# Causal scores without a mask product: a third key-row pattern, one more rounding on GpSimd, the start reordered and the loop written out

## The chip, the cores and the metric

The kernel runs on one core of one Trainium2 chip. The metric is the device time of one execution in microseconds; "before" is the median of three runs, 388.27 us (386.1 to 388.58). Lower is better. The profile is of one execution of its own.

## What is computed

The input x is (4, 512, 128) in float32. One attention block and one expert block, each with a layer norm ahead and a residual behind:

```python
q, k, v = xn @ Q_w + Q_b, xn @ K_w + K_b, xn @ V_w + V_b     # 16 heads of 64
logits = q @ k.T / sqrt(64)
logits = where(key > query, -100000.0, logits)               # causal
x = x + softmax(logits) @ v @ O_w + O_b
gate = top-2 of softmax(xn2 @ router_w.T), renormalised      # 8 experts
hidden = silu(h[..., :128]) * h[..., 128:]                   # h = xn2 @ up_proj
x = x + sum_e gate_e * (hidden_e @ down_proj_e)
```

## The kernel before

**Number format.** Float32 values are split into a high and a low float16 half, and a product is three matmuls (high by high, high by low, low by high). One engine writes the high half with a rounding copy, another the low half by subtraction.

**Items and steps.** An item is one pair of heads and one batch: 8 pairs by 4 batches, 32 items (`STEPS`), numbered 0 to 31. All engines run the same software pipeline, one step per item, each engine through its own hand-written order of calls; semaphores join them. In step s the projections of item s are made (`project`), the row maxima of item s-2 (`scores_n` on TensorE, `maxima` on VectorE), the transposed maxima of item s-3 (`max_rows`, `max_row`, `row`), the transposed scores and exponentials of item s-4 (`scores_t`, `expo`), the product with the values for item s-5 (`attend`), and normalisation and transposition of item s-6. The first six steps are one straight piece of code (`first_steps`, the fill, steps 0 to 5). Steps 6 to 29 are a hardware loop of six passes over four steps, and steps 30 to 37 are written out (the drain). After them comes the expert part. A step is told in the trace by the one matmul of `max_rows` on L1319; "T" below is its start.

**Causal scores.** `scores_t` works in eight pieces (a head and a block of 128 keys, table `ST`). In each, TensorE adds into one PSUM bank: the main product (L1352), a correction product of low key rows `KLO` with shifted query rows `QSH` over the 128 columns of the diagonal block (L1353), a product of the identity with a constant mask over the last 65 of these columns (L1354), and the correction for the columns right of the block (L1356). Rows 64 to 127 of `KLO` and `QSH` hold constants (`stair`, `hot`) that mask the first 63 columns: 64 rows, one of which carries the row maximum, so 63 are left, and the last 65 columns need the extra mask product.

**Exponentials and their halves.** ScalarE writes exp as float32 (`expo`, L683) into a ring of four buffers, in five groups per item. The high halves of groups 0, 1, 2 and 4 are written by ScalarE (`high`, L690), that of group 3 by VectorE (`high`, L1009, a CAST). GpSimd subtracts for the low halves (`low`, L503), five times per step; in the last four items VectorE takes groups 1 and 3. `attend` on TensorE waits for the last of them. ScalarE's next exponential into a buffer waits for the subtraction that frees it.

**Copies.** SyncE issues four DMAs per item that copy the halves of queries and keys into `stack` (`copies`, L363 and L364), and one that puts the row of maxima there (`row`, L352), which `scores_t` of the next step waits for. `constants` (L368) puts the constant rows into each of the four slots of `stack`, once, in the fill. SyncE's queue is in order. The weights of the output and expert part are loaded by `prepare` at steps 30 to 33 (L401, L404 twice, L407; 512 KB each).

**Start.** TensorE runs eight matmuls on constants (L1202) ahead of the first real ones. GpSimd builds the constant patterns and normalises batches 1 to 3.

**Step with a new pair of heads** (every fourth, s = 8, 12, ...): `pair_bias` on VectorE (L928) makes the bias that ScalarE needs for its first copy out of the projections (`halves_high`, L738).

## Time and profile before

| | us |
|---|---|
| median of three runs | 388.27 |
| the profiled execution's own time | 386.89 |
| its span, first to last instruction | 385.0 |
| TensorE busy | 357.8 |
| VectorE busy | 331.4 |
| ScalarE busy | 307.3 |
| GpSimd busy | 255.9 |

About 1.9 us of the profiled execution lie outside its span. PE is TensorE's matrix unit, DVE is VectorE, ACT is ScalarE, POOL is GpSimd, and SPq is SyncE's queue of DMA issues. The records of matmuls overlap, since each shows its full passage through the array; how fast they follow one another is read from the difference of their starts. In the rows of the trace the first number is the start in microseconds from the start of the span, the second the duration; in square brackets stands the idle time before an instruction and what ended it.

### The profile page before, as it was taken

How to read it: one execution, taken by the hardware profiler on the slowest of the kernel's cores; microseconds unless marked ns; L12 is line 12 of the kernel's file. 1: busy time of each engine (PE TensorE's matmuls, PEld its weight loads, DVE VectorE, ACT ScalarE, POOL GpSimd, SP SyncE). 2: the span in 40 equal slices, each digit the busy share in tenths (PEclk: the TensorE clock that was granted, in tenths of full speed). 3: DMA queues.
4: the chain of work that ended last, by engine and by line, in shares of the span. 5: the costliest groups of instructions: out<-in, count | busy, mean ns of one | idle time of the engine just before them, and what ended most of it. 6: DMA issues, size and time to landing. Idle time of an engine off the chain costs nothing. (4 is left out here: it accounts for less than half of the span.)

```text
span 385.0 us, 14385 instructions
## 1 busy us (share of the span) xinstructions
PE 357.8 (93%) x4921; PEld 269.6 (70%) x4921; DVE 331.4 (86%) x1232; ACT 307.3 (80%) x612; POOL 255.9 (66%) x231
## 2 busy tenths in 40 slices
PE   5677799999999999999999999998989999999994
PEld 1344477778777788777877778876789985566663
DVE  4788889999999999999999999999798579578567
ACT  3676788999889899899988989987893638978882
POOL 5663577677677677776767767774582228789993
PEclk9599999999999999999999999999899999999999
DMA  8678444554335543355433554558200000010010
GB/s 201 128 164 183 106 100 90 108 126 95 82 82 112 122 94 82 83 106 122 99 82 82 107 122 99 136 141 230 80 3 4 2 3 0 3 30 11 18 30 28
DMA packets 42722, 33.63 MB, mean 87 GB/s; under 512 B 9248, under 2 KB 42176, under 8 KB 42688
## 3 DMA queue, kind: packets, MB, share of 16 engines
q1 hardware_dynamic: 42144, 33.06, 38.1%
q8 instruction: 20, 0.33, 0.4%
q10 hardware_dynamic: 544, 0.13, 0.2%
q14 instruction: 14, 0.11, 0.1%
HBM read 5.85 MB, written 1.05 MB: 18 GB/s over the span
## 5 line engine op out<-in xcount | busy, mean ns | idle before, releaser
L503 POOL TENSOR_TENSOR arena<-arena 128x512 f16<-128x512 f32 x152 | 178.8, 1185 | 84.4 <-ACT arena L690 73.8
L1189 PE MATMUL bank<-arena 128*128 128x128 f16 (+3 forms) x520 | 115.0, 256 | 6.1 <-DVE arena L847 2.4
L1001 DVE CUSTOM_DVE_ANT_0 arena<-bank,arena 128x128 bf16<-128x128 f32 (+3 forms) x256 | 117.4, 487 | 2.6 <-issue 2.0
L1190 PE MATMUL bank<-arena 128*128 128x128 f16 (+3 forms) x520 | 116.0, 256 | 0.0
L1191 PE MATMUL bank<-arena 128*128 128x128 f16 (+3 forms) x520 | 114.4, 256 | 0.0
L683 ACT ACTIVATE arena<-bank 128x512 f32<-128x512 f32 x160 | 95.2, 596 | 19.9 <-PE bank L1356 18.6
L690 ACT ACTIVATE arena<-arena 128x512 f16<-128x512 f32 x128 | 81.2, 635 | 0.1
L1352 PE MATMUL bank<-arena 128*128 128x128 f16 (+3 forms) x256 | 76.4, 301 | 2.6 <-DMA arena<-arena 1.9
L1385 PE MATMUL bank<-arena 128*128 128x65 f16 x640 | 64.5, 194 | 1.1 <-issue 1.1
L1189 PEld LDWEIGHTS bank<-arena 128*128 128x128 f16 (+1 forms) x520 | 50.9, 98 | 20.3 <-issue 4.1
L1386 PE MATMUL bank<-arena 128*128 128x64 f16 x640 | 64.5, 193 | 0.0
L1387 PE MATMUL bank<-arena 128*128 128x65 f16 x640 | 64.3, 193 | 0.0
L1369 PE MATMUL bank<-arena 128*128 128x128 f16 (+3 forms) x256 | 61.1, 302 | 2.1 <-DMA arena<-arena 1.3
L1191 PEld LDWEIGHTS bank<-arena 128*128 128x128 f16 (+1 forms) x520 | 50.9, 98 | 14.2
L1385 PEld LDWEIGHTS bank<-arena 128*128 128x128 f16 x640 | 58.7, 97 | 1.6 <-issue 1.3
L1386 PEld LDWEIGHTS bank<-arena 128*128 128x128 f16 x640 | 58.6, 98 | 0.3
L1387 PEld LDWEIGHTS bank<-arena 128*128 128x128 f16 x640 | 58.7, 97 | 0.0
L1190 PEld LDWEIGHTS bank<-arena 128*128 128x128 f16 (+1 forms) x520 | 50.9, 98 | 10.2 <-issue 0.3
L738 ACT ACTIVATE arena<-bank,arena 128x512 f16<-128x512 f32 x64 | 43.9, 688 | 15.7 <-PE bank L1191 8.0
L1353 PE MATMUL bank<-arena 128*128 128x128 f16 x256 | 56.0, 219 | 0.0
L1356 PE MATMUL bank<-arena 65*128 65x384 f16 (+1 forms) x192 | 53.0, 276 | 0.0
L1017 DVE SCALAR_TENSOR_TENSOR arena<-bank,arena 128x512 f16<-128x512 f32 x64 | 47.8, 747 | 3.2 <-ACT arena L738 3.1
(112 smaller groups left out, 671.5 us busy)
## 6 DMA issues: line engine op xcount, KB each, us to landing
arena<-arena SPq DMA_DIRECT2D x64, 256.0 KB, 3.6
arena<-arena SPq DMA_DIRECT2D x72, 128.0 KB, 3.6
arena<-in_L_attn_x_dram SPq DMA_DIRECT2D x4, 256.0 KB, 3.4
arena<-in_L_ffn_up_proj_dram SPq DMA_DIRECT2D x2, 512.0 KB, 6.1
out_dram<-arena SPq DMA_DIRECT2D x8, 128.0 KB, 1.9
arena<-arena SPq DMA_DIRECT2D x32, 2.0 KB
arena<-in_L_attn_O_w_dram SPq DMA_DIRECT2D x1, 512.0 KB, 6.5
arena<-in_L_ffn_down_proj_dram SPq DMA_DIRECT2D x1, 512.0 KB, 5.3
```

Source lines behind the costliest of these rows:

```text
L503: g.tensor_tensor(Pl[:, n[1] % 2, u, :], P32[:, (5 * n[1] + u) % 4, :], Ph[:, n[1] % 2, u, :], ALU.subtract).then_inc(pl_done, 1)
L683: a.activation(P32[:, idx % 4, :], st_b[idx % 2][:, :], ACT.Exp, scale=1.0 / SC).then_inc(exp_done, 1)
L690: a.activation(Ph[:, m[1] % 2, u, :], P32[:, idx % 4, :], ACT.Identity).then_inc(pha_done, 1)
L1001: v.tensor_tensor_reduce(junk[:, idx % 2, first:first + n], sn_b[idx % 2][:, first:first + n], mask[:, S - n:S], -1.0 / SC, 3e38, ALU.add, ...
L1189: pe.matmul(dst, ah, bh, start=first, stop=False)
L1190: pe.matmul(dst, ah, bl, start=False, stop=False)
L1191: return pe.matmul(dst, al, bh, start=False, stop=last)
L1352: pe.matmul(dst, st[:, KHI, keys], st[:, QHL, rows], start=True, stop=False)
L1369: mm = pe.matmul(sn_b[idx % 2][:, first:first + P * (i + 1)], st[:, QHL, P * i:P * i + P], st[:, KHI, 0:P * (i + 1)], start=True, stop=True)
L1385: pe.matmul(dst, ph, vh, start=(j == 0), stop=False)
L1386: pe.matmul(dst[:, 0:DH], ph, vl, start=False, stop=False)
L1387: mm = pe.matmul(dst, pl, vh, start=False, stop=(j == i))
```

## The change

1. In `scores_t` the diagonal block is done by two correction products, the first 63 columns with `KLO`, the last 65 with a second copy of the same low key rows, `KLB`, whose constant rows hold another staircase (`stair_b`); `hot` has a second diagonal for it. The product with the mask is gone, and so is `mask_t`.
2. `KLB` costs two more DMAs per item in `copies`, one more in each call of `constants`, and a semaphore `klb_in` for which `scores_t` and the second `halves_low` wait. GpSimd builds one more pattern.
3. Per head and key block one entry is left unmasked (key 127 of a block for query 126). GpSimd sets it to zero afterwards, in both halves of the exponentials, with three small AFFINE_SELECTs per item (`last_masked`); `attend` waits for the third.
4. The high half of group 3 is written by GpSimd (`high`), no more by VectorE.
5. The loop is written out: `pipeline` runs all steps after the fill as straight code.
6. The fill is reordered on every engine. More matmuls on constants run at the start (ten, two and eight in place of eight). The first weights are loaded by SyncE, half of the first copies and the first three `row` DMAs are issued by ScalarE.
7. `prepare` on SyncE loads the later weights at steps 10 to 13. The load of x for the residual stays at step 33.

```diff
@@ pipeline
             first(*FIRST)
-            with eng.Fori(1, PAIRS - 1) as k:
-                for c in range(STORE - B, STORE):
-                    step((k, c))
-            for c in range(STORE - B, STORE + B):
+            for n in range(STORE, STEPS + STORE):
                 if between:
-                    between(B * (PAIRS - 1) + c)
-                step((PAIRS - 1, c))
+                    between(n)
...
@@ SyncE: copies, constants, first_steps, prepare
-                for h in range(2):
+                for h in range(1 if number(s) == 0 else 2):
                     own = slice(DH * h, DH * h + DH)
-                    sp.dma_start(stack[0:DH, r, :, h, :], halves[own, p, :, :]).then_inc(dup_done[p], 16)
+                    sp.dma_start(stack[0:DH, r, 0:4, h, :], halves[own, p, :, :]).then_inc(dup_done[p], 16)
                     sp.dma_start(stack[DH:P, r, 1:3, h, :], halves[own, p, 1:4:2, :]).then_inc(dup_done[p], 16)
+                for h in range(2):
+                    sp.dma_start(stack[0:DH, r, KLB, h, :], halves[DH * h:DH * h + DH, p, 0, :]).then_inc(klb_in[p], 16)
-                for kind, pattern in ((KLO, stair), (QSH, hot)):
+                for kind, pattern in ((KLO, stair), (QSH, hot), (KLB, stair_b)):
                 copies(n1)
                 constants(1)
-                row(n0)
                 copies(n2)
                 constants(2)
                 copies(n3)
-                row(n1)
                 constants(3)
-                row(n2)
                 copies(n4)
                 copies(n5)
-                c0 = STEPS - 2
+                c0 = 10
@@ GpSimd
+            def high(n, u):
+                pool.wait_ge(exp_done, count(n, 5, u + 1))
+                g.tensor_copy(Ph[:, n[1] % 2, u, :], P32[:, (5 * n[1] + u) % 4, :]).then_inc(phd_done, 1)
+            def last_masked(n, groups):
...
+                low_wait(pool, n, groups[-1])
...
+                for us, at_q in cells:
+                    part = Phl[:, :, n[1] % 2, us, at_q]
+                    g.affine_select(out=part, in_=part, compare_op=ALU.is_ge, fill=0.0, base=P - 2,
+                                    pattern=[[0, k] for k in part.shape[1:]], channel_multiplier=-1).then_inc(fix_done, 1)
             def step(s):
                 m, n = minus(s, EXP), minus(s, EXP + 1)
+                if live(n):
+                    high(n, 3)
                 low(n, 3)
+                last_masked(n, range(4))
                 low(n, 4)
+                last_masked(n, [4])
                 for u in range(3):
                     low(m, u)
@@ VectorE
                 if i == 0:
                     wait(dve, dup_done[r], halfcount(s, 64, 0))
+                else:
+                    wait(dve, klb_in[r], halfcount(s, 32, 0))
...
-                if live(n):
-                    high(n, 3)
@@ TensorE
-            for i in range(8):
-                pe.matmul(bank[7][:, :], identb, mask, start=True, stop=True)
+            warm(10)
             x_transposed(0)
...
+            warm(2)
...
                 values(n0)
+                warm(8)
                 x_transposed(1)
...
-                    pe.matmul(dst[:, 0:P], st[:, KLO, keys], st[:, QSH, keys], start=False, stop=False)
-                    mm = pe.matmul(dst[:, MROWS:P], identb, mask_t[:, MROWS:P], start=False, stop=(j == QT - 1))
+                    left, right = slice(P * j, P * j + MROWS), slice(P * j + MROWS, P * j + P)
+                    pe.matmul(dst[:, 0:MROWS], st[:, KLO, keys], st[:, QSH, left], start=False, stop=False)
+                    mm = pe.matmul(dst[:, MROWS:P], st[:, KLB, keys], st[:, QSH, right], start=False, stop=(j == QT - 1))
...
@@ attend
-                for u in (PL_DVE[-1:] if shared(m) else []) + [4]:
-                    low_wait(pe, m, u)
+                pe.wait_ge(fix_done, count(m, 3, 3))
```

On TensorE, in the middle of the pipeline, one group of `scores_t` with two pieces, before:

```order
L1352 MATMUL bank<-arena 128x384
L1353 MATMUL bank<-arena 128x128
L1354 MATMUL bank<-arena 128x65
L1356 MATMUL bank<-arena 128x256
L1352 MATMUL bank<-arena 128x128
L1353 MATMUL bank<-arena 128x128
L1354 MATMUL bank<-arena 128x65
```

and now:

```order
L1401 MATMUL bank<-arena 128x384
L1403 MATMUL bank<-arena 128x63
L1404 MATMUL bank<-arena 128x65
L1406 MATMUL bank<-arena 128x256
L1401 MATMUL bank<-arena 128x128
L1403 MATMUL bank<-arena 128x63
L1404 MATMUL bank<-arena 128x65
```

The number of matmuls stays; the second of each piece has 63 columns in place of 128.

On GpSimd, one step of the pipeline inside the loop, before (the five subtractions are L503; REGISTER_ALU rows are the loop's bookkeeping):

```order
L503 TENSOR_TENSOR arena<-arena 128x512
L290 REGISTER_ALU
L503 TENSOR_TENSOR arena<-arena 128x512
L290 REGISTER_ALU
L503 TENSOR_TENSOR arena<-arena 128x512 x3
```

and now (L513 is the rounding copy, L533 the subtraction, L524 the zeroing):

```order
L513 CAST arena<-arena 128x512
L533 TENSOR_TENSOR arena<-arena 128x512
L524 AFFINE_SELECT arena<-arena 128x2x4
L524 AFFINE_SELECT arena<-arena 128x2x2
L533 TENSOR_TENSOR arena<-arena 128x512
L524 AFFINE_SELECT arena<-arena 128x2x2
L533 TENSOR_TENSOR arena<-arena 128x512 x3
```

Four instructions are new, three of them ahead of the subtraction for group 4 and one behind it.

On SyncE, where the later weights are loaded, before (steps 31 to 33: `row`, four copies, a weight load, `row`, two loads, `row`):

```order
L352 DMA arena<-arena 1x8x128
L363 DMA arena<-arena 64x4x512
L364 DMA arena<-arena 64x2x512
L363 DMA arena<-arena 64x4x512
L364 DMA arena<-arena 64x2x512
L404 DMA arena<-in_L_ffn_up_proj_dram 128x4x256
L352 DMA arena<-arena 1x8x128
L407 DMA arena<-in_L_ffn_down_proj_dram 128x8x128
L412 DMA arena<-in_L_attn_x_dram 128x16x128
L352 DMA arena<-arena 1x8x128
```

and now, at steps 10 and 11 (L359 is `row`, L370 and L371 the copies, L373 the copies into `KLB`):

```order
L359 DMA arena<-arena 1x8x128
L370 DMA arena<-arena 64x4x512
L371 DMA arena<-arena 64x2x512
L370 DMA arena<-arena 64x4x512
L371 DMA arena<-arena 64x2x512
L373 DMA arena<-arena 64x512 x2
L410 DMA arena<-in_L_ffn_up_proj_dram 128x4x256
L359 DMA arena<-arena 1x8x128
```

The `row` that follows a weight load now stands behind six copies and the load, in the middle of the pipeline.

## Rows read from the trace of the kernel before

**Rows 1.** Windows (start:end, length): PE, PEld, DVE, ACT, POOL busy (instructions), PE clock, DMA share, GB/s
```profile
9.90:20.10 10.20, 7.06 (x33) 3.79 (x32) 7.49 (x28) 7.10 (x11) 7.27 (x8) 0.50 0.64 132
...
49.91:258.76 208.85, 207.57 (x3147) 162.24 (x3146) 198.39 (x793) 187.66 (x365) 149.41 (x131) 1.00 0.47 104
...
270.00:272.00 2.00, 2.00 (x12) 1.35 (x10) 1.15 (x4) 2.00 (x4) 0.83 (x1) 0.50 0.87 246
```

**Rows 2.** Timeline of PE: start, duration; step starts (L1319) and matmuls between
```profile
49.91 0.27 PE L1319 MATMUL bank<-arena 128*8 128x128 f32 x1
...
154.45 0.27 PE L1319 MATMUL bank<-arena 128*8 128x128 f32 x1
...
156.95 0.22 PE L1353 MATMUL bank<-arena 128*128 128x128 f16 x1
157.01 0.19 PE L1354 MATMUL bank<-arena 128*128 128x65 bf16 x1
157.04 0.22 PE L1189 MATMUL bank<-arena 128*128 x1
...
159.61 0.19 PE L1385 MATMUL bank<-arena 128*128 128x65 f16 x1
...
162.37 0.27 PE L1319 MATMUL bank<-arena 128*8 128x128 f32 x1
...
170.68 0.27 PE L1319 MATMUL bank<-arena 128*8 128x128 f32 x1
```

**Rows 3.** Waits from 60 to 235 us: total, times, longest
```profile
ACT arena L738 <- DVE arena L928: 4.3, 6, 0.7
```

**Rows 4.** Timeline of POOL over one step
```profile
153.08 2.27 POOL L503 TENSOR_TENSOR arena<-arena 128x512 f16<-128x512 f32 x2 [0.60 <-ACT arena L690]
155.72 1.16 POOL L503 TENSOR_TENSOR arena<-arena 128x512 f16<-128x512 f32 x1 [0.36 <-DVE arena L1009]
157.80 1.16 POOL L503 TENSOR_TENSOR arena<-arena 128x512 f16<-128x512 f32 x1 [0.93 <-ACT arena L690]
159.29 1.16 POOL L503 TENSOR_TENSOR arena<-arena 128x512 f16<-128x512 f32 x1 [0.34 <-ACT arena L690]
...
160.99 2.28 POOL L503 TENSOR_TENSOR arena<-arena 128x512 f16<-128x512 f32 x2 [0.54 <-ACT arena L690]
```

**Rows 5.** Groups of DVE's and POOL's instructions: count, busy us, mean ns
```profile
L1009 DVE CAST arena<-arena 128x512 f16<-128x512 f32 x32 | 19.4, 606 | 0.0
...
L453 POOL TENSOR_SCALAR_AFFINE_SELECT arena<-arena 64x512 f16<-64x512 f16 x1 | 0.6, 641 | 0.1
...
L436 POOL TENSOR_SCALAR_AFFINE_SELECT arena<-arena 128x128 f32<-128x128 f32 x1 | 0.3, 294 | 0.2 <-POOL arena L434 0.2
...
L444 POOL CAST arena<-arena 128x128 bf16<-128x128 f32 x1 | 0.3, 287 | 0.1
```

**Rows 6.** Timeline of SyncE's queue: copies (L363), constants (L368), rows of maxima (L352)
```profile
12.96 0.74 SPq L363 DMA_DIRECT2D arena<-arena  x1
...
21.11 0.59 SPq L363 DMA_DIRECT2D arena<-arena  x1
...
24.09 1.92 SPq L368 DMA_DIRECT2D arena<-arena  x2
...
165.40 1.14 SPq L352 DMA_DIRECT2D arena<-arena  x1
...
263.10 0.70 SPq L352 DMA_DIRECT2D arena<-arena  x1
```

**Rows 7.** The page's DMA issues: number, KB each, median us from issue to landing
```profile
arena<-arena SPq DMA_DIRECT2D x64, 256.0 KB, 3.6
```

**Rows 8.** Timeline of PE in steps 33 and 34
```profile
265.61 0.27 PE L1319 MATMUL bank<-arena 128*8 128x128 f32 x1
...
267.80 0.39 PE L1352 MATMUL bank<-arena 128*128 128x512 f16 x1 [1.92 <-DMA arena<-arena]
...
275.76 0.28 PE L1319 MATMUL bank<-arena 128*8 128x128 f32 x1
```

More of the change, by code:

```diff
@@ L904, in first_steps @@
                 maxima(n2, 3)
-                high(n0, 3)
                 maxima(n2, 4)
@@ L1200, in _, with warm @@
             pe.wait_ge(const_done, 1)
-            for i in range(8):
-                pe.matmul(bank[7][:, :], identb, mask, start=True, stop=True)
+            def warm(n):
+                for i in range(n):
+                    pe.matmul(bank[7][:, :], identb, mask, start=True, stop=True)
+            warm(10)
             x_transposed(0)
```

146 lines of the change are left out of this document (87 added, 59 removed).

## The prediction

> **What bounds the kernel now.** I read the windows first, to see which engine is full in which stretch; then the starts of the steps on PE; then the waits; then GpSimd's timeline, because the change gives that engine work.
>
> From step 6 to the end of step 31 (49.91 to 258.76, 26 steps) PE is busy 207.57 of 208.85 us at a granted clock of 1.00, that is 2.4 GHz [rows 1]. An ordinary step takes 162.37 - 154.45 = 7.92 us, a step with a new pair of heads 170.68 - 162.37 = 8.31 [rows 2]. DVE comes next with 198.39, GpSimd has 149.41 [rows 1]. So TensorE's columns set the pace here. The extra time of the pair steps has a cause in the waits: six times ScalarE stands for the bias of L928, up to 0.7 us [rows 3]. The whole stretch is 208.85 - 26 x 7.92 = 2.9 us over ordinary steps; six pair steps are 6 x 0.39 = 2.3 of it, and 0.6 is left for six entries of the loop.
>
> Outside this stretch PE waits. In the fill it is busy 7.06 of 10.20 us between 9.9 and 20.1, at the clock's lower level of 1.2 GHz [rows 1]. Step 33 takes 275.76 - 265.61 = 10.15 us; in it PE stands 1.92 us for a DMA, the row of maxima [rows 8], which was issued at 263.10 right behind a weight load [rows 6], and afterwards the clock is down to 0.50 [rows 1].
>
> **The change part by part**, against the profiled execution's 386.89 us.
>
> *Columns.* A 128-column matmul (156.95) is followed after 0.06 us, a 65-column one (157.01) after 0.03 [rows 2]. Each of eight pieces per item loses 65 columns: 65 / 2.4 GHz = 0.027 us, 0.22 per step. PE is full, so this is on the path: an ordinary step becomes 7.70. The second weight load of a piece was the identity and is now `KLB`; both are 128 columns, nothing changes. In the attention product every matmul of 64 or 65 columns has its own 128-column load, and L1354 has one too, and 0.03 holds nevertheless, so I exclude a floor above 0.03.
>
> The Trainium skill, "TensorE: Matmul & The Clock Gate", section Back-to-back issue gap, says that the spacing of load-and-multiply pairs is set by both and measures about 81 ns for 128 columns. By that the shorter matmul might save nothing, and the sum would lose 5.7 us. The trace disagrees at 0.06 and 0.03 us.
>
> *Pair steps and loop entries.* VectorE loses the CAST that stands ahead of `pair_bias`, 0.606 us on the mean [rows 5]. That is more than the 0.39 that PE loses, so the bias comes early enough and the pair steps become ordinary. The register work and the branch of the loop go too. Together 2.9 us over the stretch. So 26 steps of 7.70 are 200.2, a gain of 8.6 us.
>
> *GpSimd's new work.* This costs nothing only while it fits in idle time. Before, GpSimd's step has five subtractions at 2.28 / 2 = 1.14 us, 5.7 in all, and idle pieces of 0.36, 0.93, 0.34 and 0.54 [rows 4]. A CAST of 128 elements takes 0.287, a select 0.294 for 128 and 0.641 for 512, so 0.9 ns per element [rows 5]. The CAST of 512 is then 0.287 + 384 x 0.0009 = 0.64; below it can't be less than 0.29, above it is bounded by the two-input subtraction, 1.14. A select on 4 or 8 elements is 0.294 - 0.11 = 0.18; I take 0.19, between the bounds of nothing and 0.29.
>
> Follow one step by offsets from T = 154.45. The last subtraction of the item ahead ends at 155.35, T + 0.9; ScalarE gates it (the engine idled for L690), so with shorter steps it falls at about T + 1.05. Then the CAST, the subtraction of group 3 and two selects: 1.05 + 0.64 + 1.14 + 0.38 and 0.2 for the engine's waits on itself = T + 3.4. The subtraction of group 4 began at 157.80, T + 3.35, because it waited for ScalarE [rows 4]. So the new work ends just as its successor could start. That ends at T + 4.55, the third select at T + 4.85. `attend` began at 159.61, T + 5.16 [rows 2], and will want to begin 0.19 earlier, seven of eight pieces of `scores_t` being ahead of it: T + 4.97. A margin of 0.1 us. In a formula: with c for the CAST and three selects, the step grows by (c - 1.4) / 2, if positive; c is 0.64 + 0.57 = 1.2. What is queued behind `attend` on PE is the rest of the step, so such a stall costs its full length, 26 times.
>
> The Trainium skill, "GPSIMD Engine Reference", section Elementwise — side-by-side cycle accounting, gives 769 ns for a 512-element loop at its best; by that c is 1.34, still under 1.4. No run here shows such a CAST yet.
>
> *SyncE's queue in the pipeline.* Two more DMAs per step ahead of `row`. Four copies take 24.09 - 21.11 = 2.98 us to issue [rows 6], so 0.7 each and 1.4 more: `row`, issued at 165.40 (T + 3.0 for T = 162.37), moves to T + 4.4 and is wanted at T + 7.70 + 0.75. A transfer of copies lands 3.6 us after its issue [rows 7], which gives T + 8.0: hidden by 0.4. At steps 10 to 13 a load of 512 KB stands ahead of it as well. Step 32 shows the price before: `row` issued at 263.10 was there at 267.8, 4.7 us later [rows 6, 8]. With the load's issue `row` goes out at T + 5.6 and lands at about T + 8.7 to T + 10.3, against a want at T + 8.45: 0.2 to 1.8 us per load. Since in steps 30 and 31 such loads made no stall, I take the low end, 0.3 each, 1.2 in all; the other end is 7.
>
> *Drain.* Without those loads step 33 loses its wait of 1.92 and the half-speed stretch behind it: 10.15 becomes about 6.7, a gain of 3.4. Steps 32 to 35 have fewer columns as well, -0.4 where PE is full. The zeroing makes the last attention products later; 0.4 against me.
>
> *Fill.* Copies for item 1 were issued from 21.11, for item 0 from 12.96 [rows 6]. The new order takes the waits for maxima out of SyncE's queue, but that queue then issues per item four copies (2.98), two `KLB` copies (1.4) and three constants (3 x 0.96, from 1.92 for two [rows 6]): 7.26 us. From 12.6: half the copies 1.35, `KLB` 1.4, constants 2.9, a weight load 0.6, and item 1 starts at 18.8. Items 2, 3 and 4 start at 26.1, 33.3 and 40.6; item 4's last copy goes out 2.3 later and lands 3.6 after that, 46.5. Its scores open step 6, which began at 49.91 [rows 2]. Step 6 starts at about 46.9: a gain of 3.0. Bounds: if the clock stays at 0.50 between 9.9 and 20.1, the eight added matmuls cost 8 x 0.43 = 3.4 us there and item 1 starts 3 us later, a gain of 0; if the queue is quicker, 5.
>
> Sum: 386.9 - 8.6 - 3.4 - 0.4 - 3.0 + 1.2 + 0.4 = 373.1. I say 373.5, since the profiled execution is 1.4 us below the median of the runs and half of that may be in it.
>
> **The rivals.**
>
> *A, GpSimd late.* `attend` waits for the third select. For it: a margin of only 0.1 us. Against it: the small selects should be short. With the CAST at 1.14 and selects at 0.29, c is 2.0 and each step grows 0.3: 26 x 0.3 = 8, giving 381.5.
>
> *B, DMA late.* The loads at steps 10 to 13 cost 1 us each, and the fill gains nothing: +3 and +3, giving 379.5.
>
> *C, columns don't pay.* A matmul of 63 columns follows as slowly as one of 128 did. Against it stands the 0.03. It gives 373.5 + 5.7 = 379.
>
> *D, slower: GpSimd becomes the bound.* If a select on a strided handful costs as much as the large one, 0.64, then its cycle is 5.7 + 0.3 + 1.14 + 3 x 0.64 = 9.1 us per step and every engine follows: 26 x (9.1 - 7.7) = 36, giving 409. It decides, against about 5 us won elsewhere, once the cycle is over 8.2, that is c over 2.2.
>
> **How the numbers follow.** Forecast 0.54 (its own range 370.5 to 377), A 0.20, B 0.14, C 0.05, D 0.07. About 1% is what a measurement of this kernel tells from no change, and that lies at 384.4 and 392.2. A reaches past 384.4 in its worse third, so faster has 0.87, within 1% 0.07, slower 0.06. The range 369.5 to 382 holds the forecast, B, C and most of A; D and the worst of A are left out.
>
> **What would show each step.** The L1367 starts (`max_rows` now) 7.70 apart and no longer step at a new pair: columns and pair steps right. The 63-column matmuls 0.03 apart. GpSimd's CAST about 0.64 and selects about 0.19; PE's first attention matmul with no idle time ahead, else A. PE at L1401 idle for a DMA in steps 10 to 14 means B. Step 6 starting at 46.9, and the clock between 9.9 and 20.1, test the fill; step 33 at 6.7 the drain. The forecast is wrong if a step is over 7.9.

## The result, and the profile after

| | before | after |
|---|---|---|
| median of 20 runs each on one chip, us | 386.89 (385.73 to 391.49) | 383.86 (382.16 to 386.36) |
| the profiled execution's own time | 386.89 | 386.06 |
| its span | 385.0 | 384.0 |

The ratio is 0.9919 with a 95% interval of 0.9895 to 0.9942: the change gains 3 us, 0.8%. The prediction said 373.5, a range of 369.5 to 382.0, and 0.87 for faster by over 1%. The time is outside the range and within 1%. The profiled execution lies 2.2 us above the median of its kernel; the section on the fill shows what kind of thing that is.

The span divides at the starts of steps (in the second column those of [rows 2] and [rows 8]):

| stretch | before | predicted | after | best version (below) |
|---|---|---|---|---|
| start to step 6 | 49.91 | 46.9 | 51.45 | 48.44 |
| steps 6 to 31 | 208.85 | 201.5 | 205.52 | 202.54 |
| step 32 | 6.85 | 6.85 | 7.35 | 7.48 |
| step 33 | 10.15 | 6.7 | 7.50 | 7.54 |
| step 34 to the end | 109.24 | 109.2 | 112.18 | 109.20 |

Every stretch missed, all in one direction. Windows of the kernel after, with the columns of [rows 1] (start:end, length, PE, PEld, DVE, ACT, POOL busy, PE clock, DMA share, GB/s):

```profile
9.90:20.10 10.20, 7.23 (x38) 3.25 (x36) 8.62 (x33) 5.95 (x12) 6.82 (x7) 1.00 0.70 143
29.00:33.00 4.00, 4.00 (x16) 1.83 (x17) 3.18 (x13) 1.26 (x3) 1.63 (x1) 0.57 0.92 199
39.00:43.00 4.00, 4.00 (x26) 2.44 (x27) 3.06 (x12) 2.76 (x6) 1.77 (x3) 0.57 0.80 183
51.45:256.97 205.52, 203.71 (x3147) 157.29 (x3146) 188.06 (x767) 185.82 (x365) 180.48 (x235) 1.00 0.57 129
276.00:284.00 8.00, 6.53 (x107) 5.67 (x108) 6.75 (x9) 4.86 (x10) 6.56 (x6) 0.79 0.01 2
```

The clock column, at the lower level throughout 9.9 to 20.1 before [rows 1], now reads 1.00 there, but it falls in three other places. In the middle PE is still full; GpSimd went from 149.41 busy us [rows 1] to 180.48.

**An ordinary step**, the one that starts at 155.25; ahead of each row stand start and duration. First PE (L1367 opens a step, L1468 are the transposes, the old L1419 of the kernel before), then ScalarE and VectorE between them (L787 is `halves_high`, L1061 `halves_low`, L1049 `maxima`), then GpSimd:

```profile
155.25 0.27 PE L1367 MATMUL bank<-arena 128*8 128x128 f32 x1
...
158.91 0.19 PE L1403 MATMUL bank<-arena 128*128 128x63 f16 x1
158.94 0.20 PE L1404 MATMUL bank<-arena 128*128 128x65 f16 x1
158.98 0.33 PE L1406 MATMUL bank<-arena 65*128 65x384 f16 x1
159.21 0.52 PE L1468 MATMUL bank<-arena 128*128 128x128 f32 x3
...
163.06 0.27 PE L1367 MATMUL bank<-arena 128*8 128x128 f32 x1
```

```profile
156.21 0.69 ACT L787 ACTIVATE arena<-bank,arena 128x512 f16<-128x512 f32 x1 [0.23 <-PE bank L1233]
...
157.00 0.75 DVE L1061 SCALAR_TENSOR_TENSOR arena<-bank,arena 128x512 f16<-128x512 f32 x1 [0.56 <-ACT arena L787]
157.67 0.55 DVE L1049 CUSTOM_DVE_ANT_0 arena<-bank,arena 128x384 bf16<-128x384 f32 x1
...
158.36 0.75 DVE L1061 SCALAR_TENSOR_TENSOR arena<-bank,arena 128x512 f16<-128x512 f32 x1
```

```profile
156.10 0.61 POOL L513 CAST arena<-arena 128x512 f16<-128x512 f32 x1
...
158.02 0.42 POOL L524 TENSOR_SCALAR_AFFINE_SELECT arena<-arena 128x8 f16<-128x8 f16 x2
...
159.82 0.22 POOL L524 TENSOR_SCALAR_AFFINE_SELECT arena<-arena 128x4 f16<-128x4 f16 x1
```

The step takes 7.81 us (before 7.92 [rows 2], predicted 7.70). GpSimd is in time: its third select ends at 160.04, `attend` starts at 160.35. The other two show a chain. The first projection ends, ScalarE copies (156.21), VectorE subtracts (157.00, after standing 0.56), then takes the maxima, then subtracts again (158.36 to 159.11), and 0.10 later TensorE starts the transposes, which wait for that. The row ahead of them (158.98, 384 columns, 0.16 at the full clock) would have let them start at 159.14, so TensorE stands 0.07 here. The transposes stand at T + 3.96; before it was T + 3.94. So the four shortened pieces ahead of them saved nothing, and only the four behind them count.

The pieces themselves save less than their columns. On the mean of all pieces between 60 and 250 us, from the start of a piece's second matmul to the start of what follows its third, 0.086 us before and 0.068 now: the second is followed after 0.028 in place of 0.056, but the third, of 65 columns, after 0.035 in place of 0.029 where the correction product follows. Why the third takes longer is open; its weights are now `KLB` and no more the identity.

**The other waits of PE** from step 6 to 300 us, after, but for one of 0.23: two in the steps with the early loads, three in the end.

```profile
92.16 0.39 PE L1401 MATMUL bank<-arena 128*128 128x512 f16 x1 [0.55 <-DMA arena<-arena]
...
109.20 0.39 PE L1401 MATMUL bank<-arena 128*128 128x512 f16 x1 [1.27 <-DMA arena<-arena]
...
261.59 0.20 PE L1434 MATMUL bank<-arena 128*128 128x65 f16 x1 [0.55 <-POOL arena L524]
...
271.82 0.27 PE L1367 MATMUL bank<-arena 128*8 128x128 f32 x1 [0.94 <-DVE arena L1049]
...
277.47 0.20 PE L1434 MATMUL bank<-arena 128*128 128x65 f16 x1 [2.61 <-POOL arena L524]
```

### The profile page after: what moved, and what is told of

It is laid out like the page before. It is cut to its first block and busy times, and to the rows that moved or that the text cites. A ratio compares the mean times of both kernels' runs of the same rounds, so it can differ in the third digit from the quotient of the medians.

```text
span 384.0 us, 13493 instructions
## 1 busy us (share of the span) xinstructions
PE 357.1 (93%) x4933; PEld 265.1 (69%) x4933; DVE 321.1 (84%) x1200; ACT 305.0 (79%) x612; POOL 298.1 (78%) x362
## 5 line engine op out<-in xcount | busy, mean ns | idle before, releaser
L533 POOL TENSOR_TENSOR arena<-arena 128x512 f16<-128x512 f32 x152 | 175.4, 1162 | 28.9 <-ACT arena L739 23.1
L1049 DVE CUSTOM_DVE_ANT_0 arena<-bank,arena 128x128 bf16<-128x128 f32 (+3 forms) x256 | 117.4, 487 | 6.3 <-issue 5.6
L1231 PE MATMUL bank<-arena 128*128 128x128 f16 (+2 forms) x520 | 113.7, 255 | 2.4 <-DVE arena L1190 1.1
L1232 PE MATMUL bank<-arena 128*128 128x128 f16 (+2 forms) x520 | 115.0, 255 | 0.0
L1233 PE MATMUL bank<-arena 128*128 128x128 f16 (+2 forms) x520 | 113.5, 255 | 0.0
L1401 PE MATMUL bank<-arena 128*128 128x128 f16 (+3 forms) x256 | 76.6, 304 | 2.7 <-DMA arena<-arena 1.8
L1434 PE MATMUL bank<-arena 128*128 128x65 f16 x640 | 65.2, 195 | 3.2 <-POOL arena L524 3.2
L1419 PE MATMUL bank<-arena 128*128 128x128 f16 (+3 forms) x256 | 61.3, 303 | 6.1 <-DMA arena<-arena 4.3
L1436 PE MATMUL bank<-arena 128*128 128x65 f16 x640 | 65.2, 194 | 0.0
L1434 PEld LDWEIGHTS bank<-arena 128*128 128x128 f16 x640 | 59.1, 98 | 3.7 <-POOL arena L524 3.4
L1231 PEld LDWEIGHTS bank<-arena 128*128 128x128 f16 x520 | 50.5, 98 | 14.7 <-POOL arena L557 1.4
L1233 PEld LDWEIGHTS bank<-arena 128*128 128x128 f16 x520 | 50.5, 98 | 14.3
L1435 PEld LDWEIGHTS bank<-arena 128*128 128x128 f16 x640 | 59.0, 99 | 0.3
L1436 PEld LDWEIGHTS bank<-arena 128*128 128x128 f16 x640 | 59.1, 98 | 0.0
L1061 DVE SCALAR_TENSOR_TENSOR arena<-bank,arena 128x512 f16<-128x512 f32 x64 | 47.8, 749 | 13.4 <-ACT arena L787 13.3
L1232 PEld LDWEIGHTS bank<-arena 128*128 128x128 f16 x520 | 50.5, 98 | 9.9
L787 ACT ACTIVATE arena<-bank,arena 128x512 f16<-128x512 f32 x64 | 43.9, 687 | 11.6 <-PE bank L1233 4.7
L1404 PE MATMUL bank<-arena 128*128 128x65 f16 x256 | 50.5, 197 | 0.0
```

What stands on the lines that cost most here:

```text
L533: g.tensor_tensor(Pl[:, n[1] % 2, u, :], P32[:, (5 * n[1] + u) % 4, :], Ph[:, n[1] % 2, u, :], ALU.subtract).then_inc(pl_done, 1)
L1049: v.tensor_tensor_reduce(junk[:, idx % 2, first:first + n], sn_b[idx % 2][:, first:first + n], mask[:, S - n:S], -1.0 / SC, 3e38, ALU.add, ...
L1231: pe.matmul(dst, ah, bh, start=first, stop=False)
L1232: pe.matmul(dst, ah, bl, start=False, stop=False)
L1233: return pe.matmul(dst, al, bh, start=False, stop=last)
L1401: pe.matmul(dst, st[:, KHI, keys], st[:, QHL, rows], start=True, stop=False)
```

## The experiments

Times of stretches come from the profile of each run, medians and ratios from its timed runs; the ratio is always to the kernel before on the same chip. All edits but that of `e5_only_unrolled` are to the changed kernel.

### The chain beside TensorE

```diff
@@ VectorE, step (e1_halves_first)
-                if live(w):
-                    maxima(w, 1)
                 if live(s):
                     halves_low(s, 1)
+                if live(w):
+                    maxima(w, 1)
@@ VectorE, maxima (added in e9_no_self_wait)
-                wait(dve, max_done, count(m, 8, ([0] + SN_CUM)[g]))
-                v.memset(dummy[:, 3:4], 0.0)
+                wait(dve, max_done, count(m, 8, ([0, 0] + SN_CUM)[g]))
+                v.memset(dummy[:, 3 + idx % 2:4 + idx % 2], 0.0)
```

> The changed kernel with two calls of VectorE's step exchanged: halves_low(s, 1) ahead of maxima(w, 1). Theory, a chain beside TensorE: in an ordinary step of 7.81 us the first projection ends at T + 0.96, ScalarE's halves_high runs 0.7, VectorE's halves_low(s, 0) 0.75, maxima(w, 1) 0.69, halves_low(s, 1) 0.75, and the transposes start 0.05 to 0.1 us after that; so seven of the eight shortened pieces save nothing. With maxima(w, 1) out of this chain the transposes start at T + 3.88 or earlier and the step takes 7.70 to 7.74: 26 steps, 2 to 3 us less than the changed kernel. Rival, TensorE itself (a pair of weight load and matmul has a pace of its own that fewer columns don't shorten): the step stays at 7.81 and nothing changes. Second rival: maxima(w, 1), now later, makes scores_n(w, 3) wait, and the step is longer than 7.81.

Measured: 387.16 us, ratio 1.003 (0.9996 to 1.0065), slower than the changed kernel. The ordinary step is 7.88, not 7.7. Its rows, PE and then VectorE:

```profile
177.58 0.27 PE L1367 MATMUL bank<-arena 128*8 128x128 f32 x1
...
181.48 0.38 PE L1468 MATMUL bank<-arena 128*128 128x128 f32 x2
...
185.46 0.27 PE L1367 MATMUL bank<-arena 128*8 128x128 f32 x1
```

```profile
181.78 0.08 DVE L1049 DVE_READ_ACCUMULATOR2_ANT arena<- 128x1 f32 x1
182.00 0.06 DVE L1046 MEMSET arena<- 128x1 f32 x1
...
185.32 0.08 DVE L1049 DVE_READ_ACCUMULATOR2_ANT arena<- 128x1 f32 x1
```

The first half of the theory holds: the transposes start at T + 3.90 and not 3.96. But VectorE now takes two groups of maxima one behind the other and stands 0.14 between them (181.86 to 182.00) for its own semaphore; its last maximum is written at 185.40, and `max_rows` starts 0.06 later. So the expected size was wrong because the exchange made a second chain, VectorE's own, which ends at 7.88, 0.14 above the 7.74 of TensorE's own work. The step is longer, as the second rival said, but by another wait than its own. The expectation also had seven pieces saving nothing where the rows have four. The pair steps were 8.32 again, though the CAST is gone from VectorE here too.

> The exchange of the first run (halves_low(s, 1) ahead of maxima(w, 1)) once more, and VectorE's maxima no longer wait for its own previous group (a second cell for the small memset makes that allowed). In the first run the transposes started at T + 3.90 instead of 3.96, but two groups of maxima stood side by side with 0.22 between them, the last group ended at T + 7.74, and max_rows stood for it until T + 7.88 where TensorE's own work ended at 7.74. Theory (VectorE's last maxima are the second chain): without the 0.22 the step is 7.72 to 7.76; pair steps 7.9 to 8.1; steps 6 to 31 take 202.5 to 204 with the waits for the loads, against 205.5. Rival (VectorE waits for TensorE's scores there, not for itself): the step stays at 7.88.

Measured: 382.44 us, ratio 0.989 (0.9831 to 0.9948). The ordinary step is 7.74, a pair step 7.77, one step (16) 8.32; steps 6 to 31 take 204.19 with 2.2 us of it at the loads. The rival is out. Both chains are gone, and 7.74 is what TensorE itself needs: in the first run, too, its own work of a step ended at T + 7.74. So the 520 columns that were taken out are worth at most 0.18 us per step, 0.022 per piece, where the prediction had 0.027. The pieces themselves, at 0.018 each, make 0.15 of it, and 0.01 is the loop (`e5_only_unrolled` has 7.91). Of the 0.18 the changed kernel gets 0.11.

### The mask product, and the loop

```diff
@@ e2_old_mask: TensorE, scores_t; with it KLB, stair_b, the selects and GpSimd's CAST go, VectorE's CAST returns
-                    pe.matmul(dst[:, 0:MROWS], st[:, KLO, keys], st[:, QSH, left], start=False, stop=False)
-                    mm = pe.matmul(dst[:, MROWS:P], st[:, KLB, keys], st[:, QSH, right], start=False, stop=(j == QT - 1))
+                    pe.matmul(dst[:, 0:P], st[:, KLO, keys], st[:, QSH, keys], start=False, stop=False)
+                    mm = pe.matmul(dst[:, MROWS:P], identb, mask_t[:, MROWS:P], start=False, stop=(j == QT - 1))
```

> The changed kernel with the mask product of before (128 columns of KLO and 65 of the identity with mask_t), so without KLB, its copies and constants, the selects, and with the CAST back on VectorE. What is left of the change is the fill's order, the unrolled loop and the early loads. Theory (the mask part gives 0.11 per step and costs elsewhere): ordinary steps 7.92, pair steps 7.92 too; steps 11 and 13 without a wait of over 0.3 us for the row, because SyncE has 1.4 us less to issue per step; step 6 at 48 to 49.5 instead of 51.45; from step 34 on 109 to 110 us instead of 112.2. Together 3 to 6 us faster than the changed kernel. Rival (the mask part is what gained): slower than the changed kernel by 3 to 6 us, near the kernel before.

Measured: 381.64 us, ratio 0.9874 (0.9832 to 0.9915). Steps 6 to 31 take 207.16, without any wait at the loads; ordinary steps 7.91, pair steps 8.15 (expected 7.92); step 6 at 48.58; from step 34 on 109.28. The first theory holds but for the pair steps. In this kernel the new mask with all that belongs to it saves 3.6 us in the steps (2.6 of it 0.10 in each of 26, about 1 in the pair steps), gives 2.0 back at the loads, 0.5 in step 32 and 2.9 at the end, and has 0.2 in step 33. So the change's main part loses 1.6 us by these profiles without the fill, and 2.2 by the medians (381.64 against 383.86, though the intervals of the ratios overlap). This kernel's fill, with two constants per item and no `KLB` copies, has step 6 no earlier than the quicker fills below.

> The kernel before with one part of the change: its loop written out, nothing else. The prediction gave the loop 2.9 us over the steps 6 to 31: pair steps 8.31 become 7.92 (6 x 0.39) and 0.6 for entries. The run with the old mask product had pair steps of 8.15, so a second theory says that most of a pair step's surplus is the CAST on VectorE ahead of the bias and only 0.16 the loop: then the pair steps here are 8.15, the steps of 8.01 become 7.92, and steps 6 to 31 take 207.2 instead of 208.9: 1.7 us. Fill and the last steps stay as before.

The edit is the change's own to `pipeline`, on the kernel before. Measured: 385.75 us, ratio 0.9966 (0.9933 to 0.9998). Steps 6 to 31 take 207.09 with pair steps of 8.14: 1.8 us, as the second theory had it. Of the 0.39 of a pair step 0.17 is the loop; 0.23 is left here and 0.05 in the changed kernel, so about 0.18 goes with the mask part, in which the CAST leaves VectorE. That it is the CAST is argued and not shown: no run moved it alone in these steps. The other expectation failed: with the fill of before, unchanged, step 6 starts at 52.06 and not at 49.91, and step 33 takes 8.37 and not 10.15. The kernel before, then, varies in its fill as well.

### The loads at steps 10 to 13

```diff
@@ e4_loads_behind: SyncE, step
                 if live(s):
                     copies(s)
+                if number(s) < STEPS:
+                    prepare(number(s))
```

> The changed kernel with the four loads of steps 10 to 13 issued behind row and copies of their step, not ahead of them. Theory (the load stands ahead of the row of maxima in SyncE's queue and delays it): the waits of TensorE at steps 11 and 13 (0.55 and 1.27) go, these four steps take 31.3 us instead of 33.3, 2 us less. Rival (the DMA engines themselves are full while 512 KB move, share 0.79): the waits move a step on, to copies or row of the next step, and no more than 0.7 us is won.

Measured: 384.29 us, ratio 0.9945 (0.9907 to 0.9983). The waits move on and do not shrink:

```profile
97.55 0.39 PE L1403 MATMUL bank<-arena 128*128 128x512 f16 x1 [0.62 <-DMA arena<-arena]
...
106.68 0.39 PE L1403 MATMUL bank<-arena 128*128 128x512 f16 x1 [1.28 <-DMA arena<-arena]
...
123.06 0.39 PE L1403 MATMUL bank<-arena 128*128 128x512 f16 x1 [0.72 <-DMA arena<-arena]
```

In all 2.6 us of waiting against 1.8. But the edit does not test what it was made for. In both kernels a load is issued right behind the copies of one step and right ahead of the next `row`; it only goes out one step later. SyncE's queue in the changed kernel and then in this run:

```profile
95.69 0.59 SPq L410 DMA_DIRECT2D arena<-in_L_ffn_up_proj_dram  x1
96.32 0.71 SPq L359 DMA_DIRECT2D arena<-arena  x1
```

```profile
101.02 0.59 SPq L412 DMA_DIRECT2D arena<-in_L_ffn_up_proj_dram  x1
101.65 0.71 SPq L359 DMA_DIRECT2D arena<-arena  x1
```

So it leaves the place in the queue open. With the old mask product, and so 128 KB less to copy and 1.4 us less to issue per step, the same loads at the same place cost nothing (`e2_old_mask`), which doesn't tell the two apart either. Halving the loads does, below.

### The end

```diff
@@ e3_no_selects_end
-                if not live(n):
+                if not live(n) or shared(n):
                     return
...
-                pe.wait_ge(fix_done, count(m, 3, 3))
+                if shared(m):
+                    for u in (PL_DVE[-1], 4):
+                        low_wait(pe, m, u)
+                else:
+                    pe.wait_ge(fix_done, count(m, 3, 3))
```

> The changed kernel without the selects for the last four items (the shared ones); attend waits there for the subtractions of group 3 and 4 as before, and in these items one entry per block is not zeroed, so that part of the computation is left out. Theory (the selects behind VectorE's subtraction, and stretched beside its long weight operations, make the end late): the wait of 2.6 us ahead of the attention product at 277.5 goes, from step 34 on it takes 109 to 110 us instead of 112.2, step 32 loses its wait of 0.55: 3 us less in all. Rival (the CAST on GpSimd, or the steps' order, is what delays): the wait stays over 1.5 us and the end gains under 1.

Measured: 380.44 us, ratio 0.9854 (0.9808 to 0.9899). From step 34 on it takes 108.92, and of the 2.6 us wait 1.11 is left, with no releaser in the profile; the kernel before has such a wait of 1.15 in the same place. Step 32 stays at 7.35: its wait belongs to item 27, which still has its selects. How they come to be late in the changed kernel, GpSimd and then VectorE:

```profile
272.39 0.61 POOL L513 CAST arena<-arena 128x512 f16<-128x512 f32 x1
273.80 1.34 POOL L524 TENSOR_SCALAR_AFFINE_SELECT arena<-arena 128x8 f16<-128x8 f16 x2 [0.80 <-DVE arena L1014]
275.11 1.15 POOL L533 TENSOR_TENSOR arena<-arena 128x512 f16<-128x512 f32 x1
276.33 1.08 POOL L524 TENSOR_SCALAR_AFFINE_SELECT arena<-arena 128x4 f16<-128x4 f16 x1
...
282.03 2.41 POOL L524 TENSOR_SCALAR_AFFINE_SELECT arena<-arena 128x8 f16<-128x8 f16 x2 [1.36 <-DVE arena L1014]
```

```profile
273.03 0.69 DVE L1014 TENSOR_TENSOR arena<-arena 128x512 f16<-128x512 f32 x1 [0.24 <-POOL arena L513]
273.64 1.22 DVE L990 SCALAR_TENSOR_TENSOR arena<-arena 128x1024 f16<-128x1024 f32 x1
275.15 2.18 DVE L990 SCALAR_TENSOR_TENSOR arena<-arena 128x1024 f16<-128x1024 f32 x1 [0.30 <-ACT arena L722]
...
281.87 2.29 DVE L1006 TENSOR_TENSOR arena<-arena 128x2048 f32<-128x2048 f32 x1
```

GpSimd rounds, VectorE subtracts, and GpSimd may then zero: two hand-overs. Two selects that take 0.42 in the middle of the kernel take 1.34 beside L990 and 2.41 beside L1006, a third 1.08 for 0.22, and each ends within 0.3 us of the end of a VectorE instruction. The Trainium skill, "SBUF — State Buffer", section SBUF: two separate sides, says that a VectorE instruction with two inputs in SBUF and a GpSimd instruction that reads SBUF exclude each other for the whole of the instruction. These rows agree: L990 and L1006 have two such inputs, and the selects read SBUF. An estimate from the rows: without the stretches (1.34 - 0.42 and 1.08 - 0.22, 1.8 in all) the wait of 2.61 would be 0.8, below the 1.15 of the kernel before, so at this place they are enough to explain the loss.

```diff
@@ e11_end_on_dve: VectorE, step (GpSimd's high(n, 3) only where not shared(n), and one more wait ahead of its first selects)
                 if live(n) and shared(n):
+                    dve.wait_ge(exp_done, count(n, 5, 4))
+                    wait(dve, av_mm, count(n, 2, -2))
+                    v.tensor_copy(Ph[:, n[1] % 2, 3, :], P32[:, (5 * n[1] + 3) % 4, :]).then_inc(phd_done, 1)
                     dve.wait_ge(phd_done, count(n, 1, 1))
                     low(n, 3)
-                fill(s)
+                if number(s) == STEPS + 5:
+                    fill(s)
...
                 if live(w):
                     maxima(w, 4)
+                if number(s) != STEPS + 5:
+                    fill(s)
```

> The changed kernel with two things moved at the end alone (last four items): the CAST of group 3 back on VectorE, right ahead of its subtraction, and VectorE's long weight operations (fill) at the end of their step instead of ahead of the maxima. All of the computation is there. Theory (GpSimd's selects come late because they wait for a hand-over GpSimd to VectorE to GpSimd and are then stretched beside the long operations): steps from 34 on take 109.5 to 110.5 us where the run without selects had 108.9 and the changed kernel 110.7 to 112.6. Rival (the selects cost this whatever stands beside them): no gain, over 110.7.

Measured: 384.06 us, ratio 0.9955 (0.9921 to 0.9989); from step 34 on 112.30. No gain, as the rival had it, though the selects are short again but for the last (1.15 at 290.67, TensorE stands 1.43 behind it). Elsewhere it is now VectorE that is late with the normalisation (L1080):

```profile
274.88 3.32 DVE L992 SCALAR_TENSOR_TENSOR arena<-arena 128x1024 f16<-128x1024 f32 x2
278.12 0.24 DVE L1080 RECIPROCAL arena<-bank 128x4 f32<-128x4 f32 x2
```

```profile
280.29 0.42 POOL L526 TENSOR_SCALAR_AFFINE_SELECT arena<-arena 128x8 f16<-128x8 f16 x2 [3.17 <-DVE arena L1016]
```

So the long operations cost something wherever they stand in these steps. The run changed two things at once and can't tell what the hand-over alone costs.

### The fill

The profiles of eight kernels with nearly the same fill (e6 differs in its constants, e9 and e12 in a wait of VectorE) fall in two groups. Where the first transposes (L1239) take 1.11 or 1.12 us, step 6 starts at 51.45, 51.95 and 49.59 (after, e6, e9); where they take 0.66, it starts at 48.13, 48.38, 48.97, 48.69 and 48.44 (e1, e3, e4, e11, e12). The kernel's profile after is of the first group:

```profile
8.24 1.11 PE L1239 MATMUL bank<-arena 128*128 128x128 f32 x4 [0.68 <-DVE arena L884]
...
10.35 0.63 PE L1357 MATMUL bank<-arena 128*128 128x512 f16 x1
10.78 0.63 PE L1358 MATMUL bank<-arena 128*128 128x512 f16 x1
```

Until 12.06 us matmuls of 512 columns follow one another after 0.43 us, as at 1.2 GHz, and from there on after 0.22, although the clock column reads 1.00 from 8 to 29 us; of the two the rows are followed here. The first copies go out at 14.21 us, where the profile of e3 has 13.07. Later the column shows the lower level for 3.4 us in e9 and in each of the five quicker fills, and for 6.8 us in the other two, which have the latest step 6. So the fill of nearly the same program varies by 3 to 4 us between executions, and goes with the pace of the matmuls. The fill of the kernel before does too: 49.91 with 10.2 us at the lower level, 52.06 with 13.7 (e5).

```diff
@@ e6_constants_early: SyncE, first_steps
+                sp.wait_ge(const_done, 2)
+                constants(0)
+                constants(1)
                 copies(n0)
-                sp.wait_ge(const_done, 2)
-                constants(0)
+                constants(2)
                 load_w(2)
                 copies(n1)
-                constants(1)
+                constants(3)
                 copies(n2)
-                constants(2)
                 copies(n3)
-                constants(3)
                 copies(n4)
```

> The changed kernel with SyncE's constants issued earlier: for two buffers ahead of copies(n0), for the third behind it, for the fourth behind copies(n1). The same bytes move. Theory Q (SyncE's queue paces the fill: nine issues of 0.65 to 1 us per item): copies(n2) goes out 1 to 2 us earlier, copies(n3) and copies(n4) 3 to 4, and step 6 starts at 45.5 to 46.5 where the runs with the same fill had 48.1 to 49.0 in undisturbed executions. Rival E (the 16 DMA engines, share 0.8 to 1.1 between 8 and 43 us, pace it): step 6 stays within 0.7 of 48.4, the copies' way to landing grows instead. Rival C (PE, ScalarE and VectorE pace it): the queue then waits for lo_done, and step 6 gains about 1.

Measured: 385.61 us, ratio 0.9952 (0.991 to 0.9993); step 6 at 51.95, in the first group like the profile after with 51.45. The queue stands empty ahead of two items:

```profile
31.29 1.84 SPq L373 DMA_DIRECT2D arena<-arena  x2
34.98 0.62 SPq L370 DMA_DIRECT2D arena<-arena  x1
...
37.98 1.87 SPq L373 DMA_DIRECT2D arena<-arena  x2
43.59 0.62 SPq L370 DMA_DIRECT2D arena<-arena  x1
```

It waits 1.9 and 3.7 us for `lo_done`. So in this execution Q, the prediction's own picture of the fill, does not set step 6; the engines ahead of the copies do. For the quicker fills it is less clear. In e3 item 4's data are ready at 39.99 and its copies go out at 41.66, behind a full queue; yet TensorE waits for no DMA between 28 us and step 6 there. And in e2, whose queue stands empty ahead of every item, step 6 comes at 48.58, no earlier. Both speak against Q there as well, without a run that tests it alone. Between C and E the run does not decide, since the DMA share was 1.09 to 1.33 until 29 us.

```diff
@@ e8_setup_later: GpSimd
             pool.wait_ge(ident_done, 9)
+            pool.wait_ge(ln_done, QT)
             g.affine_select(out=stair[DH:P] ...
@@ e7_no_warm: TensorE
-            warm(2)
...
-                warm(8)
```

> The changed kernel with GpSimd's selects that make the staircases held back until VectorE has normalised the first tiles. In the profile of the changed kernel VectorE's four operations L884 take 2.06 us beside these selects, against 1.11 before. Theory P (the two engines hold each other up): L884 takes 1.1 us again, the first transposes start at 7.3 to 7.6 instead of 8.24, copies(n0) go out 0.6 to 0.9 earlier, and step 6 comes 0.5 to 1 us earlier. Rival (L884 is slow for another reason, or GpSimd's later end delays its own normalise(1)): the transposes stay at 8.24, or item 1 is later and step 6 gains nothing.

Measured: 384.24 us, ratio 0.9929 (0.9894 to 0.9965). Half right: VectorE's L884 takes 1.11 and no more 2.06 us, the first projection starts at 9.10 instead of 9.6 to 10.35, but item 1's transposes are at 14.66 instead of 14.33, as they wait for GpSimd's `normalise(1)`, and step 6 comes at 49.37. The four transposes took 1.06 us here, so this fill is not of the quicker ones either. The clean pair is e13 against e12 below, both quick: 48.33 against 48.44. What VectorE wins, GpSimd loses.

> The changed kernel without the ten matmuls that only keep TensorE awake in the fill (two ahead of the first projection, eight behind the first values). The prediction costed these eight at 3.4 us if the clock stood at its lower level and at nothing else. In the six profiles with this fill the first projection came at 10.35 us where the clock had just fallen and 0.8 to 1.1 us earlier where it had not, and step 6 at 51.5, 52.0 and 49.6 as against 48.1, 48.4, 49.0 and 48.7. Theory W (they hold the first projection up by 0.4 to 0.9 and the second transposes not at all): step 6 0.5 to 1 us earlier. Rival K (without them the clock is at 1.2 GHz for much of 9 to 24 us, as in the kernel before): the first projections take 0.43 per matmul instead of 0.21, and step 6 is no earlier, or later by up to 1.5.

Measured: 384.23 us, ratio 0.9915 (0.9882 to 0.9949), equal to the changed kernel; step 6 at 50.45. The clock:

```profile
8.00:12.50 4.50, 3.62 (x16) 1.80 (x17) 3.33 (x16) 2.05 (x6) 2.25 (x5) 0.74 1.07 199
...
17.00:24.00 7.00, 5.87 (x27) 3.32 (x27) 5.51 (x21) 5.08 (x8) 5.42 (x6) 0.51 1.08 231
```

Theory W is out: the first projection starts at 9.58 us, as in e3 (9.59) with the ten matmuls. The clock falls for much of 10 to 24 us, as rival K says, and step 6 is 1.5 to 2.3 us later than in the quicker fills. The medians don't show this difference (384.23 against 383.86), so what the ten matmuls are worth stays open.

### Three mends together

```diff
@@ e12_three_mended, beside the two edits of e9_no_self_wait and the waits of e3_no_selects_end
@@ SyncE, prepare: each load in two halves, at steps 10 to 17 (the output weights as example)
+                i, j = (c - c0) // 2, (c - c0) % 2
+                if i == 0:
+                    a = slice(PAIRS // 2 * j, PAIRS // 2 * (j + 1))
+                    sp.dma_start(oraw.rearrange("p (a m) -> p a m", a=PAIRS)[:, a, :], ...
@@ TensorE, scores_t
+                    if shared(m):
+                        pe.matmul(dst[:, P - 2:P - 1], mask[:, S - P:S], identb[:, P - 2:P - 1], start=False, stop=False)
@@ e13_and_two_more: the wait of e8_setup_later, and TensorE's step
-                if live(v):
-                    values(v)
                 if live(w):
                     scores_n(w, 2)
+                if live(v):
+                    values(v)
```

> The changed kernel with three mends. First, the exchange and the freed maxima of the run before (ordinary step 7.74). Second, the four loads of 512 KB in halves, one half at each of steps 10 to 17: if a load's 2.6 us of all DMA engines is what makes the row or the copies late, halves are hidden and the waits of 0.6 to 1.3 us go (2 to 3 us less); if it is the place in the queue, eight small waits of 0.3 or more stand there instead. Third, the last four items without selects; the entry that is left is masked by one more matmul of one column per block (eight per item, an estimated 0.03 to 0.06 us each, from the 65-column matmuls 0.03 apart), so that all is computed: from step 34 on 109 to 109.5 instead of 110.7 to 112.6, step 32 without its wait of 0.55. Together 203.9 - 2.5 = 201.5 for the steps 6 to 31, and 376 to 377.5 us in all, faster than both kernels. If one mend gives nothing, its stretch shows it: 8.4 to 9.1 at a load, 7.35 at step 32, or 111 for the end.

Measured: 377.33 us (376.97 to 378.37), ratio 0.9753 (0.9711 to 0.9794): 9.2 us faster than before, and with all of the computation in it. Ordinary steps 7.74; steps 10 to 15 with a load have 7.74 to 7.77, step 17 waits 0.35 us for a DMA and takes 8.26, step 16 takes 8.32 as in e9; from step 34 on 109.20. This settles the loads: each half stands ahead of its `row` in the queue with the same 0.59 us of issue as a whole load, now eight times and not four, and yet TensorE waits 0.35 us for DMAs in all where e9, with the same steps and whole loads, waits 1.79. It is the 512 KB at once, and not the place in the queue, that costs. Step 32 takes 7.48, since its wait (0.51 for L527) is item 27's. The one-column matmuls (L1407):

```profile
267.65 0.17 PE L1407 MATMUL bank<-arena 128*128 128x1 bf16 x1
267.68 0.19 PE L1408 MATMUL bank<-arena 128*128 128x63 f16 x1
```

> The kernel with the three mends and two more: GpSimd's selects in the setup held back as in the run of that name, and on TensorE scores_n(w, 2) ahead of values(v), so that values no longer stands 0.03 to 0.05 us for halves_low(s, 0). Theory: ordinary steps 7.71, 0.8 us less over 26 steps; step 6 0.5 to 1 earlier; 374.5 to 376.5 us. Rival: values_high, now 0.22 later, holds ScalarE's expo and scores_t up, and the steps stay at 7.74 or grow.

Measured: 378.21 us, ratio 0.9768 (0.9727 to 0.9809). The ordinary step stays at 7.74 and step 6 comes at 48.33 against 48.44: neither addition gives anything. Steps 17 and 18 wait 0.33 and 0.67 us for a DMA (step 18 takes 8.58), so halves are not quite free: 1.0 us in this profile, 0.35 in that of e12.

## Why the prediction was wrong, step by step

**Columns** (0.22 per step, 5.7 us): the mechanism was right, the term mis-sized twice. A step of TensorE alone falls by 0.18 (7.92 to 7.74): "nothing changes" did not hold for the third matmul of a piece, which is now followed after 0.035 and not 0.029. And of the 0.18 the changed kernel gets only 0.11, 2.9 us over the stretch, because "PE is full, so this is on the path" was not true of the whole step: the transposes hung on a chain of ScalarE and VectorE that ended 0.10 us ahead of them, hidden behind a busy share of 99%. In the kernel before, it had just as little to spare. e9 shows the rest of the gain to be there.

**The pace of pairs** (rival C, "columns don't pay", 379): wrong as a mechanism. A matmul of 63 columns is followed after 0.03, one of 128 after 0.06. The Trainium skill's 81 ns for 128 columns ("TensorE: Matmul & The Clock Gate", section Back-to-back issue gap) is not seen in this kernel: before 0.06, after 0.03 for 63 columns.

**Pair steps and loop entries** (2.9 us): 2.5 came. By e5 1.5 to 1.8 of it is the loop; the rest went with the mask part, and e2 points to the CAST without showing it alone.

**GpSimd's work** (hidden, CAST 0.64, selects 0.19 each, third select at T + 4.85): right in the middle of the kernel, with 0.61, 0.21, and T + 4.79; `attend` started 0.3 later. Rivals A and D did not occur there. The Trainium skill's 769 ns ("GPSIMD Engine Reference", section Elementwise — side-by-side cycle accounting) was too long for this CAST. The failure is in "the zeroing makes the last attention products later; 0.4 against me": it was 2.6 us at one place, 1.5 more than the kernel before stands there. The term was taken from the selects' time when GpSimd is alone, while the end has long VectorE operations beside it. e3's end, without the selects, is 3.3 us shorter than that of the profile after. Part of this is the clock: the same end took 110.70 us in e4 (clock 1.00 from 276 to 284 us, as in e3) and 112.76 in e8 (0.64 there). At the same clock, e4 against e3, it is 1.8.

**The loads** (1.2, up to 7): 2.0 in this profile and 1.4 to 2.2 in the others with whole loads in the same steps. The working had the row late both by the load's issue and by its own way to landing, and took the low end because steps 30 and 31 had shown no stall. e12 excludes the issue as the cause; the size of the transfer is what costs, 0.35 to 1.0 us of waiting in halves (e12, e13) in place of 1.8. That `KLB`'s 128 KB per step have a share in it fits e2 and was not tested alone.

**The last steps.** Step 33 lost its wait of 1.92 as predicted, but took 7.50 and not 6.7: PE stands 0.94 ahead of step 34 for VectorE's maxima (L1049), a wait that appears in e5 too (1.01), where the kernel before had the DMA's. Step 32 gained a wait of 0.55 for a select.

**The fill** (step 6 at 46.9, a gain of 3.0, bounds 0 to 5): this is the worst miss, 4.5 us in the profile. The working took SyncE's queue to be the path and started item 1 at 18.8; in the profile it started at 20.85, and its data were ready no sooner. e6 shows for such an execution that a shorter queue gives nothing. Some 2.5 to 3.3 us of the miss are this execution's, and go with the pace of its matmuls: in the quicker fills step 6 starts at 48.1 to 49.0, 1.2 to 2.1 late against the prediction. What the new order gains against before is not known well, for the old fill took 49.91 in one execution and 52.06 in another. The prediction's clause on the clock, "if the clock stays at 0.50 between 9.9 and 20.1", named the wrong place; the pace was low from 8 to 12 us, and the clock fell at 29 and 39 us.

**Chances.** 0.87 for faster by over 1% was far too high. The sum added four gains (8.6, 3.4, 0.4 and 3.0), each at nearly its full size, and each came out smaller. Rival B (379.5, loads dearer and no gain in the fill) was the nearest in kind; it came together with an end that no rival had.

## What to carry to other kernels

A busy share of 99% on one engine does not say that its work may shrink by 3% for 3% of gain: take for each wait in the step the engine that released it and how long before, and let the gain stop at the smallest of these distances; after that the next chain has to be moved as well, as e1 and e9 show one after the other. A small instruction on GpSimd is cheap only as long as no long VectorE instruction beside it holds it up, as L990 and L1006 did, so cost it at each place in the program, not once. Large loads moved into a full pipeline should go in pieces that are small against the slack of the transfers beside them.

## What the runs showed of the hardware that was not expected

- A matmul of one column with a 128-column weight load is followed by the next after 0.03 us, just as one of 63 or 65 columns (rows of e12). So a further cut below 63 columns would have saved nothing, and an extra product of one column costs about as much as one of 65.
- VectorE's four L884 took 2.06 us in place of 1.11 beside GpSimd's 64x512 selects, with one tensor input each; holding the selects back gave the 1.11 again (e8). GpSimd and VectorE hold each other up in both directions.
- The fill of nearly the same program took 48.1 to 52.0 us in different executions, with the matmuls' pace at 8.3 us as the first visible difference; the clock column reads 1.00 there in all of them.
- VectorE, when it waits for its own last result by semaphore, stands 0.14 us (e1, 181.86 to 182.00), enough in e1 to decide the pace of the whole pipeline.
- Step 16 took 8.32 us in e9, e12 and e13, and 7.86 in the changed kernel. In e9 VectorE stood 0.39 behind its reciprocals there with nothing late ahead of it. Its cause was not looked into.
